# A recommender's embedding look-up on TensorE: ids brought in by broadcast DMA, and a tenth table

## The chip, the cores and the metric

The kernel runs on one core of a Trainium2 chip. The metric is the device time of one execution in microseconds (us). A measurement is the median of several runs.

## The reference

For each of 512 samples, 26 embedding rows of 128 numbers are looked up, one from each table. With the dense features they make 27 vectors; all 351 dot products of two different ones, together with the dense features (twice), go through a perceptron of 607, 512, 256 and 1.

```python
e = jnp.stack([tbl_0[ids[:, 0]], ..., tbl_25[ids[:, 25]]], axis=1)
combined = jnp.concatenate([dense_features[:, None, :], e], axis=1)
interactions = jnp.einsum('bnd,bmd->bnm', combined, combined)
z = jnp.concatenate([dense_features, interactions[:, _TRIU_I, _TRIU_J]], axis=1)
h = jnp.concatenate([z, r_dense_features], axis=1)
h = jnp.maximum(h @ W_top1 + b_top1, 0.0)
h = jnp.maximum(h @ W_top2 + b_top2, 0.0)
y = h @ W_top3
```

Nine tables have 1,000 rows, nine have 1,250, seven have 12,500 and one has 125,000; all numbers are float32.

## The kernel before

**Two ways to look up.** The nine tables of 1,000 rows (LOOKUP and LAST, L23) are looked up for all 512 samples by TensorE: a table, on 125 partitions with 8 chunks of rows each, is multiplied with a one-hot matrix of its ids. The other 17 tables are gathered by GpSimd from HBM, one indirect DMA for each table and tile of 128 samples, 68 in all (L311), in six groups a tile of 4, 4, 4, 3, 1 and 1 tables (gather_groups, L42). Gathered rows lie by sample and have to be transposed by TensorE (group, L374; L379) and copied out of PSUM into x_all (L260) by VectorE or ScalarE, as the list BY_V says (L119). The buffer emb holds two tiles, so a gather for tile t waits for the transposes of the same group of tile t-2 (L309).

**One look-up.** SP loads a table in two DMAs, of 112 and 13 partitions (load_table, L273), into a ring of five. The ids of all nine tables come as a [9, 512] tile (L280), are cast (L490), and TensorE spreads one row of them over 128 partitions of a PSUM bank by a matmul (spread_ids, L344; L348), three look-ups ahead. Four banks serve as `want` (L245). VectorE compares the bank with the row numbers for six of the eight chunks in two instructions (L502); ScalarE makes the other two chunks as relu(1 - |id - row|) (L579, L586). The table is split into a rounded part, copied by ScalarE (L584, s_part0), and the rest, subtracted by VectorE (L506, s_part1), so that two passes of float32r matmuls, 16 a look-up (L358), give the value. ScalarE copies the result out of one of two banks (L591), which the look-up after next waits for (L352).

**After the look-ups**, for each of four tiles: a Gram matrix for each sample (L395, 128 pairs of weight load and matmul in four parts q), transposes by VectorE (L529, nine a tile), zt (L406) and its copy (L264), layer 1 from pairs (L427) and from dense features (L419), layer 2 (L443) and layer 3 (L452). The weights are loaded by SP behind the last table.

**Order.** The order of all this is a list written out by hand in steps (L55). TensorE, VectorE and ScalarE each walk through the same list and do their part of each step, so it sets the order of each engine's queue. VectorE and ScalarE prepare look-up i+3 at the step of look-up i. SP and GpSimd have programs of their own (L269, L297).

Of the kernel before, what the change touches and what calls it, by code (L numbers as in the profile page):

```python
# [22 lines left out]
LOOKUP = [0, 16, 17, 19, 20, 21, 25, 5]  # L23
LAST = 11
# [30 lines left out]
def steps(lookups):  # L55

    after_lookup = {
        2: [("group", 0, 0)],
        3: [("group", 0, 1)],
        4: [("group", 0, 2)],  # L60
        5: [("group", 0, 3)],
        7: [("group", 0, 4), ("group", 0, 5)],
        8: [("inputs", 0, 0), ("inputs", 0, 1)],
# [9 lines left out]
    def half(t, h):  # L73
        return [("layer1", t, 2 * h), ("layer1", t, 2 * h + 1)]
# [4 lines left out]
    def behind(t):  # L79
        return [("layer2", t - 1, 0), ("layer2", t - 1, 1), ("dense", t, 0), ("layer3", t - 1, 0)]  # L80

    order += groups(1, 0) + gram(0, groups(1, 1), groups(1, 2), groups(1, 3), [("dense", 0, 0)])
    order += groups(1, 4, 5) + groups(2, 0) + [("zt", 0, 0)] + groups(2, 1)
    order += gram(1, half(0, 0), half(0, 1), groups(2, 2), behind(1)) + [("zt", 1, 0)] + groups(2, 3, 4, 5)
    order += gram(2, half(1, 0), half(1, 1), groups(3, 0), behind(2)) + [("zt", 2, 0)] + groups(3, 1, 2)
    order += half(2, 0) + groups(3, 3, 4, 5) + gram(3, half(2, 1), [], [], behind(3)) + [("zt", 3, 0)]
    return order + half(3, 0) + half(3, 1) + [("layer2", 3, 0), ("layer2", 3, 1), ("layer3", 3, 0)]


def build(nc, dense, ids, lookup_ids, tables, W1, W1_pairs, b1, W2, b2, W3, out):  # L90
# [20 lines left out]
    RING = 3  # L111
    TABLES = 5
# [5 lines left out]
    uses = [step for step in STEPS if step[0] in ("inputs", "group", "zt")]  # L118
    BY_V = [("inputs", 0, 0)] + [("group", t, g) for t, g in ((0, 0), (0, 2), (1, 1), (1, 3), (2, 1), (2, 3), (3, 1), (3, 3))]  # L119
    COPIED_BY = ["V" if use in BY_V else "A" for use in uses]  # L120
    NC = K1 + K2 + K2
    assert N % NCH == 0 and N <= QUAD and TABLES <= NL and RCH[:-1] == [RMIN] * (NL - 1) and CH <= P and K1 == 4 and PACKS == QUAD and K2 == 2 and TILES == 4 and NG == 6
    assert all(c * RP == tables[f].shape[0] for c, f in zip(RCH, LOADED))

    with ExitStack() as ctx:  # L125
# [16 lines left out]
        row = sb("row", [P, len(KINDS), RMAX], F32)  # L142
# [18 lines left out]
        y = ids_i[0:1, :].bitcast(F32)  # L161
# [5 lines left out]
        mm_ps = banks("mm_ps", 2)  # L167

# [9 lines left out]
        s_ids = sem("s_ids")  # L178
        s_ids_r = sem("s_ids_r")
        s_pick = sem("s_pick")  # L180
        s_x0 = sem("s_x0")
        s_row = sem("s_row")
        s_want = sem("s_want")
# [85 lines left out]
        def _(sp):  # L269
# [3 lines left out]
            def load_table(o):  # L273
                if o >= TABLES:
                    sp.wait_ge(s_part1, o - TABLES + 1)
# [41 lines left out]
        def _(pe):  # L317
# [5 lines left out]
            def inputs():  # L323
                u = tr_use("inputs", 0, 0)
                pe.wait_ge(s_dense, 16)
                tr_free(u)
                for t in range(TILES):
                    last = nc.tensor.transpose(tr_ps[u % 2][:, t * P:(t + 1) * P], dense_sb[:, t, :], ident[:])
                last.then_inc(s_tr, 1)

            def columns():
                u = tr_use("inputs", 0, 1)
                pe.wait_ge(s_small, 48)
                tr_free(u)
# [341 lines left out]
```

## Time and profile before

| | |
|---|---|
| median of 3 runs | 116.71 us (115.43 to 117.43) |
| the profiled execution's own time | 116.66 us |
| its span, first to last instruction | 113.7 us |
| mean granted TensorE clock | 0.969 of full speed |
| busy: PE (TensorE) | 97.3 us (86%) |
| busy: POOL (GpSimd) | 70.6 us (62%) |
| busy: DVE (VectorE) | 63.3 us (56%) |
| busy: ACT (ScalarE) | 53.5 us (47%) |
| moved by DMA | 11.44 MB |

PE is TensorE's matmuls and PEld its weight loads, which overlap them; SP is the engine that only issues DMAs. Busy shares are of the whole span. A float32 matmul stands in the trace as two records. The mean of a group of PE records also holds the time queued behind others, so matmul costs are better read from stretches of the timeline. Some matmul records can be missing. L with a number is a line of the kernel.

### The profile page before, as it was taken

The numbers are of one execution on the slowest core, as the hardware profiler recorded it, in microseconds if no ns is written. First come the engines' busy times: TensorE is split into PE (matmuls) and PEld (weight loads), VectorE is DVE, ScalarE is ACT, GpSimd is POOL, SyncE is SP. The second block draws the span as 40 slices with busy tenths as digits, with TensorE's granted clock in tenths as the row PEclk, the third lists the DMA queues.
The fourth block names the chain that finished last, engine by engine and source line by source line (L and its number), as shares of the span: only waits on it lengthen the run. The fifth ranks groups of instructions, "written<-read, shape, count | busy, mean of one in ns | idle before, by whom it ended". The sixth has DMA issues, their size and how long they took to land.

```text
span 113.7 us, 3368 instructions
## 1 busy us (share of the span) xinstructions
PE 97.3 (86%) x1481; PEld 77.6 (68%) x1481; DVE 63.3 (56%) x91; ACT 53.5 (47%) x83; POOL 70.6 (62%) x75
## 2 busy tenths in 40 slices
PE   4949999999959999958995999869997935999792
PEld 4626767768636888846873888738896814997780
DVE  5399999999999999641264221811026230036110
ACT  4199999999996693642116003150221402012121
POOL 2777778788787786877777776777777660000000
PEclk9999999999999999996799999999999999599999
DMA  2999999999996111112211222122222110000000
GB/s 41 249 272 232 235 256 242 239 222 249 262 230 187 50 49 46 46 46 58 63 52 46 72 56 53 46 68 53 52 62 53 52 46 23 6 6 0 0 0 1
DMA packets 5876, 11.44 MB, mean 101 GB/s; under 512 B 1973, under 2 KB 3005, under 8 KB 5862
## 3 DMA queue, kind: packets, MB, share of 16 engines
q1 hardware_dynamic: 3686, 6.77, 24.6%
q0 software_dynamic: 2176, 4.46, 16.0%
q8 instruction: 11, 0.18, 0.6%
q14 instruction: 3, 0.02, 0.1%
HBM read 11.23 MB, written 0.00 MB: 99 GB/s over the span
## 4 chain that ended last, share of the span: by engine, by line
PE 58%; POOL 20%; issue 9%; DVE 4%; ACT 3%; DMA 2%; POOLq 1%; ACTq 0%
PE mm_ps L358 32%; POOL emb L311 20%; PE gram_ps L395 6%; PE tr_ps L379 6%; PE mm_ps L427 5%; DVE zf L529 2%; PE mm_ps L321 2%; DMA emb<-in_tbl,idx 2%; PE gram_ps L348 2%; PE l_ps L443 2%; PE l_ps L348 2%; ACT apart L579 1%; POOLq L125 1%; PE l_ps L452 1%; DVE x_all L511 1%
## 5 line engine op out<-in xcount | busy, mean ns | idle before, releaser
L311 POOL DMA_INDIRECT emb<-in_tbl,idx x68 | 69.8, 1026 | 22.1 <-issue 19.8
L358 PE MATMUL mm_ps<-hot_ring,part_ring 125*128 125x512 f32 x144 | 37.7, 412 | 1.4 <-ACT part_ring L584 1.4
L358 PEld LDWEIGHTS mm_ps<-hot_ring,part_ring 125*128 125x128 f32 x144 | 27.1, 195 | 9.0 <-ACT part_ring L584 2.2
L529 DVE STREAM_TRANSPOSE zf<-gram_ps 128x96 f32<-128x96 f32 x36 | 10.2, 283 | 17.6 <-PE gram_ps L395 16.5
L379 PE MATMUL tr_ps<-ident,emb 128*128 128x128 f32 x68 | 12.4, 296 | 7.6 <-DMA emb<-in_tbl,idx 3.3
L502 DVE TENSOR_TENSOR hot_ring<-gram_ps,row 125x1536 fp32r<-125x1536 f32 x10 | 17.1, 1750 | 1.4 <-PE l_ps L348 1.3
L260 ACT COPY x_all<-tr_ps 128x128 f32<-128x128 f32 (+2 forms) x16 | 8.4, 545 | 15.3 <-PE tr_ps L379 15.2
L379 PEld LDWEIGHTS tr_ps<-ident,emb 128*128 128x128 f32 x68 | 8.1, 146 | 10.6 <-issue 5.7
L395 PE MATMUL gram_ps<-x_all 128*32 128x27 f32 x1024 | 14.3, 201 | 1.2 <-ACT x_all L260 1.0
L395 PEld LDWEIGHTS gram_ps<-x_all 128*32 128x32 f32 x1024 | 12.0, 117 | 4.4 <-issue 1.7
L427 PE MATMUL mm_ps<-zt,w1z 126*128 126x128 f32 x96 | 13.8, 300 | 0.6 <-ACT zt L264 0.6
L591 ACT COPY x_all<-mm_ps 128x512 f32<-128x512 f32 x9 | 10.8, 1202 | 6.3 <-PE mm_ps L358 6.2
L502 DVE TENSOR_TENSOR hot_ring<-l_ps,row 125x1536 fp32r<-125x1536 f32 x8 | 13.6, 1747 | 0.0
L427 PEld LDWEIGHTS mm_ps<-zt,w1z 126*128 126x128 f32 x96 | 12.5, 209 | 1.0 <-ACT zt L264 0.8
L260 DVE COPY x_all<-tr_ps 128x512 f32<-128x512 f32 (+1 forms) x8 | 5.1, 640 | 11.8 <-PE tr_ps L379 11.8
L506 DVE TENSOR_TENSOR part_ring<-table_ring,part_ring 125x1024 fp32r<-125x1024 f32 x9 | 10.9, 1213 | 0.0
L608 ACT ACTIVATE h<-mm_ps,cols 128x128 f32<-128x128 f32 x8 | 2.5, 364 | 17.5 <-PE mm_ps L427 17.5
L586 ACT ACTIVATE hot_ring<-apart 125x1024 fp32r<-125x1024 f32 x9 | 9.7, 1078 | 0.0
L584 ACT CAST part_ring<-table_ring 125x1024 fp32r<-125x1024 f32 x9 | 9.5, 1060 | 0.0
L443 PE MATMUL l_ps<-h,w 128*128 128x128 f32 x64 | 8.1, 280 | 0.0
L536 DVE TENSOR_SCALAR h<-mm_ps,cols 128x128 f32<-128x128 f32 x8 | 2.4, 347 | 10.2 <-PE mm_ps L427 10.2
L443 PEld LDWEIGHTS l_ps<-h,w 128*128 128x128 f32 x64 | 7.5, 192 | 0.1
(39 smaller groups left out, 53.5 us busy)
## 6 DMA issues: line engine op xcount, KB each, us to landing
table_ring<-in_tbl SPq DMA_DIRECT2D x9, 448.0 KB
emb<-in_tbl,idx POOLq DMA_INDIRECT x68, 3.1
w1z<-in_W_pairs SPq DMA_DIRECT2D x1, 756.0 KB
w<-in_W_top SPq DMA_DIRECT2D x1, 512.0 KB, 11.7
table_ring<-in_tbl SPq DMA_DIRECT2D x9, 52.0 KB
dense_sb<-in_r_dense_features SPq DMA_DIRECT2D x1, 256.0 KB, 4.1
w1a<-in_W_top SPq DMA_DIRECT2D x1, 256.0 KB, 4.8
w1d<-in_W_top SPq DMA_DIRECT2D x1, 256.0 KB, 7.2
```

What stands on the lines that cost most here:

```text
L260: return copy(xt[:, t * P:(t + 1) * P, f:f + n], tr_ps[tr_use("group", t, g) % 2][:, 0:n * P].rearrange("p (f s) -> p s f", f=n))
L311: nc.gpsimd.indirect_dma_start(out=emb[:, t % 2, COL[f], :], out_offset=None, in_=tables[f], in_offset=bass.IndirectOffsetOnAxis(ap=idx[:, ...
L358: last = nc.tensor.matmul(mm_ps[o % 2][:, 0:B], part(o, k)[:, c * D:(c + 1) * D], hot(o, c, c + 1), start=(c == 0 and k == 0), stop=(c == ...
L379: last = nc.tensor.transpose(tr_ps[u % 2][:, i * P:(i + 1) * P], emb[:, t % 2, COL[f], :], ident[:])
L395: last = nc.tensor.matmul(gram_ps[j * QUAD:(j + 1) * QUAD, i * QUAD:i * QUAD + N], x_all[:, s * N:s * N + QUAD], xt[:, s, :], start=True, ...
L427: last = nc.tensor.matmul(layer1_ps(m), w1z[:, k, m * P:(m + 1) * P], zt[:, k, :], start=False, stop=(k == NCH - 1), skip_group_check=True)
L443: last = nc.tensor.matmul(layer2_ps(m), w2[:, k, m * P:(m + 1) * P], h1[:, k, :], start=(k == 0), stop=(k == K1 - 1))
L502: nc.vector.tensor_tensor(hot(o, lo, hi), want(o)[0:RP, :].unsqueeze(1).to_broadcast(shape), row[0:RP, k, lo:hi].unsqueeze(2).to_broadcast ...
L506: nc.vector.tensor_tensor(part(o, 1), table(o), part(o, 0).bitcast(F32), ALU.subtract).then_inc(s_part1, 1)
L529: nc.vector.transpose(zf[:, :, end - QUAD:end], gram[:, c:c + NCH, :]).then_inc(s_zf, 1)
L586: nc.scalar.activation(hot(o, c, c + BY_ACT), apart[:], ACT.Relu, bias=1.0, scale=-1.0).then_inc(s_hot_act, 1)
L591: nc.scalar.copy(xt[:, :, LOADED[o] + 1], mm_ps[o % 2][:, 0:B]).then_inc(s_lcopy, 1)
```

## The change

- LAST becomes table 18, with 1,250 rows, so 10 chunks on each of 125 partitions; table 11 moves into LOOKUP. Ten tables are looked up by TensorE, and 16 gathered in five groups of 4, 4, 4, 3 and 1: 64 gathers.
- The ids of a look-up come by a DMA of its own, which writes one row of 512 ids on 125 partitions of `want`, a ring of four in SBUF (int32). ScalarE issues the first three ahead of all else, SP the others between the tables, each from the fifth on behind a wait for the buffer.
- The row numbers for VectorE's compare lie in a PSUM bank. Transposed dense features and bias columns go to the Gram's banks, early, and are copied by steps of their own (inputs_copy after look-up 6).
- The subtraction is done in two halves. The order per table is compare, half, compare, half (for the first table both compares first). TensorE waits for each half on its own.
- ScalarE copies a table's rounded part first, ahead of the copy of the look-up's result, and makes its two chunks after both.
- The order after the look-ups is new: dense parts of layer 1 in two steps, zt ahead of layer 3, other places of groups and of layer 1. Three steps of 8, 4 and 2 matmuls of the identity (keep_warm) stand between the last groups and in the last Gram.

```diff
-LOOKUP = [0, 16, 17, 19, 20, 21, 25, 5]
-LAST = 11
+LOOKUP = [0, 16, 17, 19, 20, 21, 25, 5, 11]
+LAST = 18
...
-        2: [("group", 0, 0)],
-        3: [("group", 0, 1)],
-        4: [("group", 0, 2)],
-        5: [("group", 0, 3)],
-        7: [("group", 0, 4), ("group", 0, 5)],
-        8: [("inputs", 0, 0), ("inputs", 0, 1)],
+        1: [("inputs", 0, 0), ("columns", 0, 0)],
+        3: [("group", 0, 0)],
+        4: [("group", 0, 1)],
+        5: [("group", 0, 2)],
+        6: [("inputs_copy", 0, 0)],
+        7: [("group", 0, 3)],
+        8: [("group", 0, 4)],
...
+    order += groups(1, 0)
+    order += gram(0, groups(1, 1), dense(0, 0), dense(0, 1), groups(1, 2, 3, 4))
+    order += [("zt", 0, 0)]
+    order += gram(1, layer1(0, 0, 1), layer1(0, 2, 3), groups(2, 0), layer2(0) + dense(1, 0, 1))
+    order += [("zt", 1, 0), ("layer3", 0, 0)] + groups(2, 1, 2) + layer1(1, 0) + groups(2, 3, 4)
+    order += gram(2, layer1(1, 1), layer1(1, 2), layer1(1, 3), layer2(1) + dense(2, 0, 1))
+    order += [("zt", 2, 0), ("layer3", 1, 0)] + groups(3, 0) + layer1(2, 0, 1) + groups(3, 1) + layer1(2, 2, 3)
+    order += groups(3, 2) + [("warm", 3, 8)] + groups(3, 3) + [("warm", 3, 4)] + groups(3, 4)
+    order += gram(3, dense(3, 0), dense(3, 1), [("warm", 3, 2)], layer2(2) + [("layer3", 2, 0), ("zt", 3, 0)])
+    return order + layer1(3, 0, 1, 2, 3) + layer2(3) + [("layer3", 3, 0)]
...
+    WANTS = 4
...
+    BY_V = [("group", t, g) for t, g in ((0, 3), (0, 4), (1, 1), (2, 1), (2, 3), (3, 1), (3, 3))]
...
-        ids_i = sb("ids_i", [NL, B], I32)
-        ids_r = sb("ids_r", [NL, B], F32R)
-        pick = sb("pick", [NL, NL, P], F32R)
+        want = sb("want", [RP, WANTS, B], I32)
...
+        row = l2_ps[1][:, 0:len(KINDS) * RMAX].rearrange("p (k c) -> p k c", k=len(KINDS))
+        dense_tr = gram_ps[:, 0:B]
+        cols_tr = gram_ps[:, BANK:BANK + NC]
...
-        def want(o):
-
-            return [gram_ps[:, 0:BANK], gram_ps[:, BANK:2 * BANK], l2_ps[0][:], l2_ps[1][:]][o % 4]
+        def half_cut(o):
+
+            return [0, RCH[o] // 2 * D, RCH[o] * D]
+
+        def load_want(engine, o):
+
+            engine.dma_start(want[:, o % WANTS, :], lookup_ids[o].partition_broadcast(RP)).then_inc(s_want[o], 16)
...
+                    sp.wait_ge(s_part1, 2 * (o - TABLES + 1))
...
-            sp.dma_start(ids_i[:], lookup_ids).then_inc(s_ids, 16)
...
+                if WANTS - 1 <= o + 1 < NL:
+                    if o + 1 >= WANTS:
+                        sp.wait_ge(s_hot, 2 * (o + 1 - WANTS + 1))
+                        sp.wait_ge(s_apart, BY_ACT * (o + 1 - WANTS + 1))
+                    load_want(sp, o + 1)
...
            def lookup(o):
                 if o >= 2:
                     pe.wait_ge(s_lcopy, o - 1)
-                for k, made in enumerate((s_part0, s_part1)):
-                    pe.wait_ge(made, o + 1)
+                for k in range(2):
                     for c in range(RCH[o]):
                         if k == 0:
+                            if c == 0:
+                                pe.wait_ge(s_part0, o + 1)
                             one_hot_made(o, c)
+                        elif c * D in half_cut(o):
+                            pe.wait_ge(s_part1, 2 * o + 1 + half_cut(o).index(c * D))
                         last = nc.tensor.matmul(mm_ps[o % 2][:, 0:B], part(o, k)[:, c * D:(c + 1) * D],
                                                 hot(o, c, c + 1), start=(c == 0 and k == 0),
                                                 stop=(c == RCH[o] - 1 and k == 1))
-                    if k == 0 and o + 3 < NL:
-                        spread_ids(o + 3, want(o + 3)).then_inc(s_want, 1)
                 last.then_inc(s_look, 1)
...
+            def keep_warm(t, n):
+
+                pe.wait_ge(s_h2a, t - 1)
+                for _ in range(n):
+                    nc.tensor.matmul(l2_ps[1][:, P:2 * P], ident[:], ident[:], start=True, stop=True)
...
+            def compare(o, i):
+                k, lo, hi = KINDS.index(RCH[o]), hot_cut(o)[i], hot_cut(o)[i + 1]
+                shape = [RP, hi - lo, B]
+                nc.vector.tensor_tensor(hot(o, lo, hi), want[:, o % WANTS, :].unsqueeze(1).to_broadcast(shape),
+                                        row[0:RP, k, lo:hi].unsqueeze(2).to_broadcast(shape),
+                                        ALU.is_equal).then_inc(s_hot, 1)
+
+            def second_part(o, i):
+                lo, hi = half_cut(o)[i], half_cut(o)[i + 1]
+                if i == 0:
+                    dve.wait_ge(s_part0, o + 1)
+                nc.vector.tensor_tensor(part(o, 1)[:, lo:hi], table(o)[:, lo:hi], part(o, 0)[:, lo:hi].bitcast(F32),
+                                        ALU.subtract).then_inc(s_part1, 1)
 
             def build(o):
-                dve.wait_ge(s_want, o + 1)
-                if o > 0:
-                    dve.wait_ge(s_apart, BY_ACT * (o + 1))
+
+                if o == 0:
+                    dve.wait_ge(s_row, 1)
+                dve.wait_ge(s_want[o], 16)
                 if o >= RING:
                     dve.wait_ge(s_look, o - RING + 1)
-                k, cuts = KINDS.index(RCH[o]), hot_cut(o)
-                for lo, hi in zip(cuts, cuts[1:]):
-                    shape = [RP, hi - lo, B]
-                    nc.vector.tensor_tensor(hot(o, lo, hi), want(o)[0:RP, :].unsqueeze(1).to_broadcast(shape),
-                                            row[0:RP, k, lo:hi].unsqueeze(2).to_broadcast(shape),
-                                            ALU.is_equal).then_inc(s_hot, 1)
-                dve.wait_ge(s_part0, o + 1)
-                nc.vector.tensor_tensor(part(o, 1), table(o), part(o, 0).bitcast(F32), ALU.subtract).then_inc(s_part1, 1)
+                if o == 0:
+                    compare(o, 0)
+                    compare(o, 1)
+                    second_part(o, 0)
+                    second_part(o, 1)
+                else:
+                    compare(o, 0)
+                    second_part(o, 0)
+                    compare(o, 1)
+                    second_part(o, 1)
...
+            def first_part(o):
+                act.wait_ge(s_table[o], 32)
+                if o >= RING:
+                    act.wait_ge(s_look, o - RING + 1)
+                nc.scalar.copy(part(o, 0), table(o)).then_inc(s_part0, 1)
...
+            for o in range(WANTS - 1):
+                load_want(act, o)
             for o in range(RING):
                 build(o)
             for what, t, i in STEPS:
-                if what == "lookup":
+                if what == "lookup" and i + RING < NL:
+                    first_part(i + RING)
                     lookup_copy(i)
-                    if i + RING < NL:
-                        build(i + RING)
-                elif what == "inputs" and i == 1:
+                    distance(i + RING)
+                    one_hot(i + RING)
+                elif what == "lookup":
+                    lookup_copy(i)
+                elif what == "columns":
                     columns_copy()
```

## Rows read from the trace of the kernel before

**Rows 1.** The page: DMA busy tenths in 40 slices (2.84 us each), GB/s; shares of the chain

```profile
DMA  2999999999996111112211222122222110000000
GB/s 41 249 272 232 235 256 242 239 222 249 262 230 187 50 49 46 46 46 58 63 52 46 72 56 53 46 68 53 52 62 53 52 46 23 6 6 0 0 0 1
...
PE mm_ps L358 32%; POOL emb L311 20%; PE gram_ps L395 6%; PE tr_ps L379 6%; PE mm_ps L427 5%; DVE zf L529 2%; PE mm_ps L321 2%; DMA emb<-in_tbl,idx 2%; PE gram_ps L348 2%; PE l_ps L443 2%; PE l_ps L348 2%; ACT apart L579 1%; POOLq L125 1%; 
```

**Rows 2.** The chain that ended last, in order of time: start us, us, what

```profile
15.49 0.43 PE gram_ps L348
15.92 3.85 PE mm_ps L358 x16
...
92.28 2.47 DMA emb<-in_tbl,idx
...
111.92 0.25 ACT ids_i L621
```

**Rows 3.** Groups of instructions, each shape apart: busy us, mean ns; idle before

```profile
L502 DVE TENSOR_TENSOR hot_ring<-gram_ps,row 125x1536 fp32r<-125x1536 f32 x10 | 17.1, 1750 | 1.4 <-PE l_ps L348 1.3
...
L506 DVE TENSOR_TENSOR part_ring<-table_ring,part_ring 125x1024 fp32r<-125x1024 f32 x9 | 10.9, 1213 | 0.0
L591 ACT COPY x_all<-mm_ps 128x512 f32<-128x512 f32 x9 | 10.8, 1202 | 6.3 <-PE mm_ps L358 6.2
...
L584 ACT CAST part_ring<-table_ring 125x1024 fp32r<-125x1024 f32 x9 | 9.5, 1060 | 0.0
...
L490 DVE CAST ids_r<-ids_i 9x512 fp32r<-9x512 int32 x1 | 0.4, 415 | 0.7 <-DMA ids_i<-in_lookup_ids 0.7
```

**Rows 4.** Timeline: VectorE from 12 to 24 us, and ScalarE's first copy of a table

```profile
13.20 1.21 DVE L506 TENSOR_TENSOR part_ring<-table_ring,part_ring 125x1024 fp32r<-125x1024 f32 x1
...
17.66 1.21 DVE L506 TENSOR_TENSOR part_ring<-table_ring,part_ring 125x1024 fp32r<-125x1024 f32 x1
...
22.13 1.21 DVE L506 TENSOR_TENSOR part_ring<-table_ring,part_ring 125x1024 fp32r<-125x1024 f32 x1
...
6.39 1.04 ACT L584 CAST part_ring<-table_ring 125x1024 fp32r<-125x1024 f32 x1
```

**Rows 5.** Timeline of all engines from 40 to 75 us: the first Gram matmuls

```profile
52.57 1.08 PE L395 MATMUL gram_ps<-x_all 128*32 128x27 f32 x64
```

**Rows 6.** The tile idx: the gathers' durations, first and last start

```profile
L311 POOL DMA_INDIRECT emb<-in_tbl,idx x68: 940/944/1820, 3.0 to 92.3; - x68
```

**Rows 7.** Timeline of GpSimd from 12 to 24 us: gathers on their own

```profile
13.41 1.82 POOL L311 DMA_INDIRECT emb<-in_tbl,idx  x1 [0.30 <-issue]
...
18.03 1.67 POOL L311 DMA_INDIRECT emb<-in_tbl,idx  x1 [0.30 <-issue]
...
22.50 1.66 POOL L311 DMA_INDIRECT emb<-in_tbl,idx  x1 [0.30 <-issue]
```

**Rows 8.** Busy time of each engine in stretches, granted clock, DMA share, GB/s

```profile
core 0: us, PE busy (x) PEld busy (x) DVE busy (x) ACT busy (x) POOL busy (x), PEclk, DMA share, GB/s
3.50:4.50 1.00, 0.97 (x4) 0.65 (x3) 0.43 (x2) 0.00 (x0) 0.70 (x2) 1.00 0.99 368
12.00:24.00 12.00, 12.00 (x53) 9.05 (x52) 12.00 (x9) 12.00 (x16) 9.70 (x8) 1.00 1.03 238
52.50:112.20 59.70, 50.71 (x1292) 43.02 (x1291) 17.43 (x54) 13.36 (x32) 30.97 (x33) 0.95 0.16 40
```

**Rows 9.** Waits of TensorE from 52 to 113 us: us, times, longest

```profile
PE tr_ps L379 <- DMA emb<-in_tbl,idx: 3.3, 4, 1.6
```

**Rows 10.** Timeline of TensorE from 75 to 114 us: layers 1 and 2, a lone group

```profile
75.46 0.30 PE L379 MATMUL tr_ps<-ident,emb 128*128 128x128 f32 x1 [0.29 <-issue]
...
80.12 1.60 PE L427 MATMUL mm_ps<-zt,w1z 126*128 126x128 f32 x12
...
83.97 2.05 PE L443 MATMUL l_ps<-h,w 128*128 128x128 f32 x16
...
96.31 2.93 PE L427 MATMUL mm_ps<-zt,w1z 126*128 126x128 f32 x12
```

More of the change, by code:

```diff
@@ L71, in gram, with layer1, dense, layer2 @@
         return [step for q in range(4) for step in [("gram", t, q)] + list(between[q])]
-    def half(t, h):
-        return [("layer1", t, 2 * h), ("layer1", t, 2 * h + 1)]
+    def layer1(t, *which):
+        return [("layer1", t, m) for m in which]
+    def dense(t, *which):
+        return [("dense", t, h) for h in which]
     def groups(t, *which):
         return [("group", t, g) for g in which]
[L79 to L87, printed above, removed]
+    def layer2(t):
+        return [("layer2", t, 0), ("layer2", t, 1)]
+    order += groups(1, 0)
[8 more added lines that the diff above has]
+    return order + layer1(3, 0, 1, 2, 3) + layer2(3) + [("layer3", 3, 0)]
 def build(nc, dense, ids, lookup_ids, tables, W1, W1_pairs, b1, W2, b2, W3, out):
@@ L116, in build @@
     STEPS = steps(NL)
[L118 to L119 removed]
+    uses = [step for step in STEPS if step[0] in ("group", "zt")]
+    BY_V = [("group", t, g) for t, g in ((0, 3), (0, 4), (1, 1), (2, 1), (2, 3), (3, 1), (3, 3))]
     COPIED_BY = ["V" if use in BY_V else "A" for use in uses]
     NC = K1 + K2 + K2
[L122 removed]
+    assert N % NCH == 0 and N <= QUAD and TABLES <= NL and RCH[:-1] == [RMIN] * (NL - 1) and CH <= P and K1 == 4 and PACKS == QUAD and K2 == 2 and TILES == 4 and NG == 5
     assert all(c * RP == tables[f].shape[0] for c, f in zip(RCH, LOADED))
@@ L177, in build @@
         s_out = sem("s_out")
-        s_ids = sem("s_ids")
-        s_ids_r = sem("s_ids_r")
-        s_pick = sem("s_pick")
         s_x0 = sem("s_x0")
         s_row = sem("s_row")
-        s_want = sem("s_want")
+        s_want = [sem(f"s_want{o}") for o in range(NL)]
+        s_inputs = sem("s_inputs")
+        s_columns = sem("s_columns")
+        s_dense_t = sem("s_dense_t")
+        s_cols = sem("s_cols")
         s_table = [sem(f"s_table{o}") for o in range(NL)]
@@ L408, in zt_chunks, with layer1_dense @@
                 last.then_inc(s_tr, 1)
-            def layer1_dense(t):
-                if t == 0:
+            def layer1_dense(t, h):
+                if t == 0 and h == 0:
                     pe.wait_ge(s_w1sum, 1)
-                    tr_copied(tr_use("inputs", 0, 0))
+                    pe.wait_ge(s_dense_t, 1)
                     pe.wait_ge(s_lcopy, NL)
+                elif h == 0:
+                    pe.wait_ge(s_h1v, 2 * t)
                 else:
-                    pe.wait_ge(s_h1v, 2 * t)
                     pe.wait_ge(s_h1a, 2 * t)
-                for m in range(K1):
+                for m in range(h * K1 // 2, (h + 1) * K1 // 2):
                     nc.tensor.matmul(layer1_ps(m), w1a[:, m * P:(m + 1) * P], dense_t[:, t * P:(t + 1) * P],
@@ L479, in _ @@
                     layer3(t)
+                elif what == "warm":
+                    keep_warm(t, i)
         @block.vector
@@ L555, in _ @@
                     build(i + RING)
-                elif what == "inputs" and i == 0:
+                elif what == "inputs_copy":
                     inputs_copy()
```

75 lines of the change are left out of this document (32 added, 43 removed).

## The prediction

> **What bounds the kernel now.** I read the page first. Its busy times put TensorE at 86%, but the busy share is an average over two stages with different limits, and the shares of the chain of waits beside them [rows 1] name both: the look-up of nine tables up to about 50 us, where the chain is almost wholly look-up matmuls (L358, 32% of the span), and then GpSimd's gathers (20%). The same chain in order of time [rows 2] ends the gathers with a landing at 94.75 us, behind which stand 17.4 us of work for the last tile.
>
> The look-up stage has two engines nearly level. A look-up on TensorE is 16 matmuls in 3.85 us, plus the one that spreads a later row of ids, 0.43 us [rows 2], and now and then a group of transposes. VectorE does two compares and a subtraction per table; in its timeline the subtractions start at 13.20, 17.66 and 22.13 us, so one table takes it 4.47 us with no idle time between [rows 4]. TensorE never waits long for it, but VectorE has no slack either. The first Gram matmul of tile 0 starts at 52.57 us [rows 5], and from there to the end of the last copy (111.92 + 0.25 = 112.17 us) [rows 2] it is 59.6 us. Call the first moment G: before it stands the look-up, behind it four tiles of work.
>
> The gathers: the first starts at 3.0, the last at 92.3 us [rows 6], so 67 pitches in 89.3 us. In the timeline of GpSimd the pitch is 1.25 us (median 0.94 of work, 0.30 of issue) except that a gather takes 1.66 or 1.82 us when it starts while a subtraction runs: 13.41 within 13.20 to 14.41, 18.03 within 17.66 to 18.87, 22.50 within 22.13 to 23.34 [rows 4, 7]. 67 x 1.25 = 83.8, so these delays are 5.5 us in all.
>
> **The change, part by part.** The sum is made against the profiled execution: 116.66 us, with a span of 113.7; the last copy ends at 112.17, so 4.5 us lie behind that copy and outside the span. The median of the runs shown is 116.71, the same within 0.1%.
>
> *A tenth table, VectorE.* A compare of 1,536 elements takes 1.75 us and a subtraction of 1,024 takes 1.21 [rows 3]: 1.05 ns an element and 0.14 us fixed, of which 0.08 overlaps the next instruction, as the pitch of 4.47 shows. Halving the subtraction makes two of 0.60 instead of one of 1.13: +0.07, so 4.54 us a table. The tenth has 10 chunks: two compares of 2,048 elements (2.20 each) and two halves of 640 (0.73): 5.87. All ten: 9 x 4.54 + 5.87 = 46.7 us. The compare with ids in SBUF as int32 and its rows in PSUM is in no row; now too it has one operand in each memory, only exchanged, so I take the same 1.75. Bounds: the cast of the ids, the one row with an int32 source, does 512 elements in 0.415 us [rows 3], or 0.81 ns each and 1.24 us for a compare; the subtraction, with both operands in SBUF, 1.18 ns each and 1.82 us. That is 1.0 us a table less, or 0.1 more.
>
> *Spreading by matmul goes.* Six times 0.43 us leave TensorE's path between look-ups [rows 2], and the four at the start go. This gains nothing where VectorE is the limit; it makes TensorE 3.85 against VectorE's 4.54. What is late next is VectorE, then the loads.
>
> *Ids by broadcast.* Each table now needs 125 rows of 2 KB, 250 KB, written by DMA: 2.5 MB more, beside 5.1 MB of tables, 0.26 of dense features and the gathers. What the DMA engines can do: with the first table nearly alone they moved 368 GB/s, 23 for each of 16 engines; with tables and gathers together 238 GB/s at a busy share of 1.0, so 14.9 each [rows 8]. Before, they are full until 37 us and then a fifth busy [rows 1], so the added 2.5 MB would fit into the look-up stage if all 16 share it. But do they? The kernel cuts each table's 125 rows into 112 and 13 (L271 to L278), 112 being a multiple of 16; the broadcast is one load of 125 rows, uncut. If its rows go in equal shares, 125 allows 5 engines with 25 rows each, and not 16. No row of this trace shows how many engines a load uses. I take the 5, as the explicit cut of the tables is the nearest thing. Then each of the five carries, up to the last table, 10 x 25 x 2 KB = 512 KB of ids, 9 x 31 + 39 = 320 KB of tables, 16 of dense: 848 KB, and 4 KB more for each gather, 3.1 KB/us. At 23 KB/us from 2.2 us on this ends at (51 + 848)/19.9 = 45 us; at 14.9 at (33 + 848)/11.8 = 75 us. In the first 15 us all engines are behind (14.9: 190 KB done); after that eleven of them have little, and the five run nearer to the rate alone. With 21.5: (322 + 658)/18.4 = 53 us. I take 53.
>
> The Trainium skill, "DMA: Bandwidth & Descriptors", section "Why a DMA increments its semaphore by 16 and not by 1", says that such a DMA runs on the largest number of engines up to 16 that divides the slowest dimension of both its sides, with 100 partitions on 10 engines as its example. By that rule 125 partitions run on 5, and the time is the forecast's; without it, it is rival B's. No row here shows the number.
>
> *Who waits for the last table.* ScalarE now runs the copy of table o+3 ahead of the copy of look-up o, so a late table also holds back the copy that the look-up after next needs (two banks). From the landing of the tenth table: its copy 1.04 x 10/8 = 1.3 [rows 3], copy of look-up 6 1.2 [rows 3], look-up 8 3.8, look-up 9 20 x 0.24 = 4.8, its copy 1.2: 12.3 us. G = 53 + 12 = 65 in round numbers. VectorE alone would allow: first ids at about 7 + 46.7 + 2.9 (16 matmuls behind the last compare, less one half-subtraction) + 1.3 = 58; it is hidden. The inputs' copies on VectorE (1.17 + 0.69), now ahead of the last two look-ups, hide behind the late tables; without that cover they cost 1.9 us before G. Weights are queued behind the tenth table on SP: 1 MB is needed 10 us later, and lands in about 4.
>
> *Gathers.* 63 pitches: 78.8 us. Twenty halves of 0.60 to 0.73 us meet a start half as often and hold it half as long each: 10 x 0.3 = 3.0 us instead of 5.5. Last start at 3.0 + 78.8 + 3.0 = 84.8, landing 2.5 later at 87. TensorE needs it at G + 41 = 106: no limit any more. Four gathers less are worth 5 us there and nothing here. The buffers of tile 2 are released by group 4 after look-up 8 (about 59 us), its gather being due at 64: no new stall.
>
> *After G.* 59.6 us before. Gone: the waits for gathers, 3.3 us [rows 9], and the slow clock in tile 3, where 12 matmuls of layer 1 take 2.93 instead of 1.60 us [rows 10], 1.3, as nothing makes TensorE wait there now. Added: 14 matmuls to keep warm. They were to fill waits for gathers; with no such waits they are on the path. Such a matmul is of layer 2's size, whose 8 matmuls (16 records) take 2.05 us [rows 10], some of it overlap with the next: 0.24 each, 3.3 us (lower bound nothing, if TensorE waited anyway). The group of one table that goes (three times behind G) held TensorE 0.30 us each time [rows 10]: 0.9. The order inside the Gram parts moves the same work; zt ahead of layer 3 saves nothing at the end, since both wait for VectorE's transposes. 59.6 - 3.3 - 1.3 + 3.3 - 0.9 = 57.4.
>
> Sum: 65 + 57.4 = 122.4, plus the 4.5 us behind the last copy: 126.9 us. Forecast 126.9.
>
> **The rivals.** *B: the broadcasts spread over all 16 engines.* For it: no row shows otherwise, and there is room behind 37 us [rows 1]. At the start 1.3 MB (ids of three tables, ids for gathers, first table) must pass at 0.24 MB/us: table 0 lands at 2.2 + 5.4, and 0.8 that I allow for its completion, = 8.4, its copy ends 9.3, and from there VectorE needs 1.2 + 8 x 4.54 + 5.87 = 43.4: 52.7. Behind it 2.9 + 1.3: G = 56.9, end 114.3, time 118.8. *C: faster.* B's spread, first table as early as before (ScalarE copied it from 6.39 us on [rows 4]), G = 54.9, and the new order closes the hand-offs: in the window from 52.5 to 112.2 us TensorE is busy for 50.7 of 59.7 [rows 8], so 9.0 are idle, of which 3.3 are the gathers' [rows 9]; were 3.5 of the other 5.7 gone, 54.9 + 53.9 + 4.5 = 113.3. It decides from G at 56 or less. Against it: most of those gaps stand behind VectorE's nine transposes per tile, which stay. *D: the five engines stay at 14.9*, or reading one row 125 times is slower still: 75 + 12 + 57.4 + 4.5 = 149.
>
> **How the numbers follow.** A measurement of this kernel can tell about 2% from no change: under 114.4 or over 119.0. Forecast, five engines: 0.58, with its own range 120 to 138 (landing at 45 gives 58 + 57.4 + 4.5 = 120, as VectorE then decides). B: 0.24, mostly within 2%. C: 0.10. D: 0.08. Faster 0.10; same 0.20; slower 0.70. The range leaves out C's lower half and D: 114.5 to 138.
>
> **What would show it.** Right: ScalarE's copies of tables and VectorE's compares with idle time ended by DMA; TensorE's first Gram matmul near 65 us; DMA busy share around 0.3 to 0.5 for long, with low GB/s; no waits for gathers in tile 3; 14 warm matmuls in 3.3 us. Wrong: compares back to back at 4.54 us a table (B), G below 57, or gathers still last in tile 3, which would turn the warm matmuls into cover.

## The result, and the profile after

Over four executions the changed kernel takes 133.56 us in the median (131.26 to 135.93), the kernel before beside it 116.69 (115.43 to 117.43). The ratio is 1.1335, with a 95% interval of 1.1136 to 1.1535: slower, by 13%. The ratio leaves out executions over 1.5% slower than the fastest of their kernel, the medians don't; so the ratio stands for some 132 us where the median says 133.56. The profiled execution took 132.32 us.

First the page of the kernel after: how busy the DMA engines are, in tenths, in 40 slices of 3.26 us; the GB/s moved; and the shares of the chain of waits that ended last. They answer to [rows 1].

```profile
DMA  2999775866986999844212212122000000000000
GB/s 48 217 278 230 182 212 165 237 193 178 233 229 184 257 260 239 219 148 144 75 40 65 57 49 65 45 64 59 3 5 5 0 5 0 5 5 0 0 5 1
...
PE 40%; DMA 23%; DVE 21%; issue 7%; ACT 4%; SPq 2%
```

The loads have become 23% of the chain; before, DMA appears in it only with 2%, the last gather, while the gathers' 20% on GpSimd is gone. And the loads last to the 18th slice, 59 us, not to 37. More bytes alone (14.37 MB) would fill the slices with nines; here many of them stand at 5 to 8 while something waits.

The same chain in order of time (start us, us, what) shows the two loads, and what stands behind the second; it answers to [rows 2].

```profile
4.30 14.53 DMA table_ring<-in_tbl
...
18.85 1.05 ACT part_ring L606
...
41.12 15.50 DMA table_ring<-in_tbl
...
56.64 0.03 ACT part_ring L606
...
57.80 1.17 ACT x_all L636
...
59.02 3.93 PE mm_ps L370 x16
...
63.06 4.59 PE mm_ps L370 x20
...
69.09 0.92 PE gram_ps L407 x51
```

The second table is on its way for 14.5 us, the tenth for 15.5. Behind the tenth, the first Gram matmul, G, comes at 69.09 us, where before it stands at 52.57 [rows 5]. The last copy ends at 128.94, so 59.85 us lie behind G (59.6 before), and 3.4 behind that copy.

The waits name the same place: of each line for its releaser, us, times, longest.

```profile
ACT part_ring L606 <- DMA table_ring<-in_tbl: 11.7, 6, 6.0
PE mm_ps L370 <- ACT part_ring L606: 10.5, 2, 7.9
DVE part_ring L519 <- ACT part_ring L606: 7.6, 4, 5.1
```

ScalarE waits for tables, and VectorE and TensorE wait for ScalarE. To see when, read VectorE's timeline (start us, us, the instruction; in brackets the idle time before it), which answers to [rows 4].

```profile
19.93 0.69 DVE L519 TENSOR_TENSOR part_ring<-table_ring,part_ring 125x512 fp32r<-125x512 f32 x1 [5.09 <-ACT part_ring L606]
...
24.47 0.69 DVE L519 TENSOR_TENSOR part_ring<-table_ring,part_ring 125x512 fp32r<-125x512 f32 x1
...
29.00 0.69 DVE L519 TENSOR_TENSOR part_ring<-table_ring,part_ring 125x512 fp32r<-125x512 f32 x1
...
57.93 0.83 DVE L519 TENSOR_TENSOR part_ring<-table_ring,part_ring 125x640 fp32r<-125x640 f32 x1 [0.68 <-ACT part_ring L606]
...
60.87 0.82 DVE L519 TENSOR_TENSOR part_ring<-table_ring,part_ring 125x640 fp32r<-125x640 f32 x1
```

VectorE's idle time is at the two ends of the look-up stage. Between them VectorE goes at 4.53 us a table (24.47 to 29.00) without a pause. The windows say it in one line each (window, its length, then busy time of each engine with its instructions, granted clock, DMA share, GB/s).

```profile
12.00:24.00 12.00, 8.03 (x23) 5.87 (x24) 6.91 (x7) 5.93 (x8) 9.24 (x10) 0.92 0.70 189
24.00:48.00 24.00, 21.54 (x95) 16.67 (x95) 24.00 (x23) 22.22 (x28) 18.53 (x18) 0.97 0.82 223
48.00:60.00 12.00, 8.31 (x37) 6.34 (x36) 10.98 (x9) 9.98 (x13) 9.13 (x10) 1.00 0.77 200
```

Compare the first with [rows 8]: the same 12 to 24 us at a share of 1.03 and 238 GB/s before, and 0.70 and 189 now, though the second table's load is late until 18.85. The DMA engines as a group have time to spare and the load is late all the same, which is what a load spread over few of them looks like. From 24 to 48 us VectorE is busy all the time.

### The profile page after: what moved, and what is told of

Its sections match the earlier page's. It is cut to its first block, busy times and chain, and to the rows that moved or that the text cites. A ratio compares the mean times of both kernels' runs of the same rounds, so it can differ in the third digit from the quotient of the medians.

```text
span 130.5 us, 3453 instructions
## 1 busy us (share of the span) xinstructions
PE 100.3 (77%) x1515; PEld 83.0 (64%) x1515; DVE 67.1 (51%) x101; ACT 58.8 (45%) x85; POOL 64.6 (50%) x72
## 2 busy tenths in 40 slices
DMA packets 7185, 14.37 MB, mean 110 GB/s; under 512 B 1979, under 2 KB 3011, under 8 KB 7170
## 4 chain that ended last, share of the span: by engine, by line
PE 40%; DMA 23%; DVE 21%; issue 7%; ACT 4%; SPq 2%
DMA table_ring<-in_tbl 23%; DVE hot_ring L511 11%; PE mm_ps L440 10%; PE gram_ps L407 10%; PE mm_ps L370 7%; DVE zf L560 6%; PE tr_ps L389 5%; DVE part_ring L519 4%; PE l_ps L474 3%; PE mm_ps L432 2%; PE l_ps L466 2%; PE tr_ps L418 2%; ACT x_all L275 1%; PE l_ps L457 1%; ACT x_all L636 1%
## 5 line engine op out<-in xcount | busy, mean ns | idle before, releaser
L330 POOL DMA_INDIRECT emb<-in_tbl,idx x64 | 63.8, 997 | 25.2 <-issue 18.6
L370 PE MATMUL mm_ps<-hot_ring,part_ring 125*128 125x512 f32 x164 | 43.5, 421 | 18.0 <-ACT part_ring L606 10.5
L370 PEld LDWEIGHTS mm_ps<-hot_ring,part_ring 125*128 125x128 f32 x164 | 32.2, 202 | 27.8 <-ACT part_ring L606 11.2
L511 DVE TENSOR_TENSOR hot_ring<-want,l_ps 125x1536 fp32r<-125x1536 int32 (+1 forms) x20 | 35.9, 1802 | 5.5 <-DMA want<-in_lookup_ids 5.5
L519 DVE TENSOR_TENSOR part_ring<-table_ring,part_ring 125x512 fp32r<-125x512 f32 (+1 forms) x20 | 13.9, 700 | 7.6 <-ACT part_ring L606 7.6
L606 ACT CAST part_ring<-table_ring 125x1024 fp32r<-125x1024 f32 (+1 forms) x10 | 10.7, 1067 | 12.2 <-DMA table_ring<-in_tbl 11.7
L616 ACT ACTIVATE apart<-want,minus_row 125x512 f32<-125x512 int32 x20 | 13.3, 716 | 3.6 <-DMA want<-in_lookup_ids 3.6
L275 ACT COPY x_all<-tr_ps 128x512 f32<-128x512 f32 (+2 forms) x13 | 7.7, 599 | 12.6 <-PE tr_ps L389 12.6
L389 PE MATMUL tr_ps<-ident,emb 128*128 128x128 f32 x64 | 10.2, 277 | 1.9 <-issue 1.9
L622 ACT ACTIVATE hot_ring<-apart 125x1024 fp32r<-125x1024 f32 x10 | 10.6, 1061 | 0.3
L275 DVE COPY x_all<-tr_ps 128x384 f32<-128x384 f32 (+2 forms) x7 | 4.0, 590 | 11.4 <-PE tr_ps L389 11.4
```

The source lines that it names most:

```text
L275: return copy(xt[:, t * P:(t + 1) * P, f:f + n], tr_ps[tr_use("group", t, g) % 2][:, 0:n * P].rearrange("p (f s) -> p s f", f=n))
L330: nc.gpsimd.indirect_dma_start(out=emb[:, t % 2, COL[f], :], out_offset=None, in_=tables[f], in_offset=bass.IndirectOffsetOnAxis(ap=idx[:, ...
L370: last = nc.tensor.matmul(mm_ps[o % 2][:, 0:B], part(o, k)[:, c * D:(c + 1) * D], hot(o, c, c + 1), start=(c == 0 and k == 0), stop=(c == ...
L389: last = nc.tensor.transpose(tr_ps[u % 2][:, i * P:(i + 1) * P], emb[:, t % 2, COL[f], :], ident[:])
L511: nc.vector.tensor_tensor(hot(o, lo, hi), want[:, o % WANTS, :].unsqueeze(1).to_broadcast(shape), row[0:RP, k, lo:hi].unsqueeze(2).to_broa ...
L519: nc.vector.tensor_tensor(part(o, 1)[:, lo:hi], table(o)[:, lo:hi], part(o, 0)[:, lo:hi].bitcast(F32), ALU.subtract).then_inc(s_part1, 1)
```

## The experiments

All times are medians of several executions against the kernel before on the same chip (116.44 us, 116.1 and 116.11 for the three groups of runs), but for one run of a single execution, which is named. They start from the kernel after unless said otherwise.

**128 rows.** The broadcasts write 128 partitions instead of 125. Nothing reads the three more.

```diff
-        want = sb("want", [RP, WANTS, B], I32)
+        want = sb("want", [P, WANTS, B], I32)
...
-            engine.dma_start(want[:, o % WANTS, :], lookup_ids[o].partition_broadcast(RP)).then_inc(s_want[o], 16)
+            engine.dma_start(want[:, o % WANTS, :], lookup_ids[o].partition_broadcast(P)).then_inc(s_want[o], 16)
...
```

> The broadcast of a row of ids goes to 128 partitions instead of 125, the last three unused; nothing else differs from the changed kernel. Theory (125 rows run on five DMA engines, 128 on all sixteen): no wait for ids or tables behind the first table, VectorE back to back, first Gram matmul near 57 us instead of 69.1, time 118 to 121. Rival (it is the 2.5 MB as such, or the reading of one 2 KB row over and over): 2% more bytes, so 132 to 134 as before the edit.

Measured: 121.0 us (120.47 to 121.66), ratio 1.0405 (1.0337 to 1.0474). More bytes, and 12.6 us less by the medians, 9.3 points of the ratio, which are 10.8 us. First its windows, then its VectorE timeline.

```profile
12.00:24.00 12.00, 10.62 (x44) 8.18 (x43) 10.87 (x11) 10.98 (x14) 9.05 (x10) 1.00 1.05 244
24.00:48.00 24.00, 21.99 (x98) 16.98 (x97) 24.00 (x21) 23.39 (x30) 18.42 (x19) 1.00 1.05 227
48.00:60.00 12.00, 10.23 (x86) 8.07 (x85) 9.60 (x11) 7.74 (x9) 9.26 (x10) 1.00 0.63 157
```

```profile
14.00 0.69 DVE L519 TENSOR_TENSOR part_ring<-table_ring,part_ring 125x512 fp32r<-125x512 f32 x1 [1.13 <-ACT part_ring L606]
...
53.86 0.81 DVE L519 TENSOR_TENSOR part_ring<-table_ring,part_ring 125x640 fp32r<-125x640 f32 x1
```

The DMA engines are full again, 1.05 in 12 to 24 us and in 24 to 48 us, where it was 0.70 and 0.82. The subtraction for the second table starts at 14.00 instead of 19.93, which is 5.9 us earlier, and the last at 53.86 instead of 60.87, 7.0 earlier. G is at 59.67 instead of 69.09, 9.4 earlier (near 57 was expected; the second table is still a little late here). So of the price of the five engines 5.9 us arise at the start, 1.1 at the last tables on VectorE, and 2.4 between VectorE's end and G. Behind G there are 1.2 more, to which we come below: 10.6 in all, and the two profiled executions are 10.7 apart (132.32 and 121.66).

The pages also show over how many engines a broadcast is spread. Queue q10 carries only ScalarE's three broadcasts; its row gives packets, MB and share. First the kernel after, then this one:

```profile
q10 hardware_dynamic: 390, 0.77, 2.5%
q10 hardware_dynamic: 432, 0.79, 2.4%
```

That is 130 packets a load for 125 rows, and 144 for 128 rows. The traces have one packet of 2 KB for each row, and 5 and 16 packets of 4 bytes besides. One such small packet for each engine that takes part is my reading of them; it gives 5 engines and 16. The trace names no engine.

**100 and 25 rows.** The same 125 rows in two loads of 100 and 25.

```diff
-            engine.dma_start(want[:, o % WANTS, :], lookup_ids[o].partition_broadcast(RP)).then_inc(s_want[o], 16)
+            for lo, hi in ((0, 100), (100, RP)):
+                engine.dma_start(want[lo:hi, o % WANTS, :], lookup_ids[o].partition_broadcast(hi - lo)).then_inc(s_want[o], 16)
```

> The broadcast in two loads, of 100 and of 25 partitions. Theory (number of engines is the largest that divides the rows, from the lowest engine on): ten and five engines, so the five carry 15 rows a table instead of 25, 636 KB up to the last table instead of 848: last table near 42 to 45 us, where VectorE decides again, time 120 to 124. Rival (the bytes as such): no gain, 132 to 134; one load more in each step, so rather more.

Measured: 129.02 us (126.31 to 129.34), 4.5 less than after, G at 65.58, the tenth table's copy at 53.2 us. It lies between the two, as its rows do if 100 go in ten shares and 25 in five, and the packets say the same, 140 a load, which is 125 + 10 + 5:

```profile
q10 hardware_dynamic: 420, 0.77, 2.8%
```

Bytes and destination are those of the kernel after, so it is the way in which the rows are shared out that costs. But the size was missed: 120 to 124 us was expected, with the last table at 42 to 45, and it came some 8 us later. The five fullest engines carry 636 KB here, so by the prediction's sum 15.6 KB/us each with the gathers (an estimate), less than in the kernel after. Near that, 14.9, is what each moved in [rows 8] with all engines busy, and the busy share from 24 to 48 us is 0.96 here, against 0.82. That the engines slow each other down would fit this; it wasn't tried.

**No warm matmuls.** The three steps of 8, 4 and 2 are left out; the output is the same, since they only keep TensorE going.

```diff
-    order += groups(3, 2) + [("warm", 3, 8)] + groups(3, 3) + [("warm", 3, 4)] + groups(3, 4)
-    order += gram(3, dense(3, 0), dense(3, 1), [("warm", 3, 2)], layer2(2) + [("layer3", 2, 0), ("zt", 3, 0)])
+    order += groups(3, 2) + groups(3, 3) + groups(3, 4)
+    order += gram(3, dense(3, 0), dense(3, 1), [], layer2(2) + [("layer3", 2, 0), ("zt", 3, 0)])
```

> The changed kernel without its 14 warm matmuls. Theory (no wait for gathers is left to fill, so they stand on the path): 3.3 us less, 129 to 130.5. Rival (they keep the clock up in the last tile and pay for themselves): same time or more, with a granted clock that falls in the last 20 us earlier than it does with them.

Measured: 130.06 us (129.09 to 131.27), ratio 1.1178 (1.107 to 1.1286), against 1.1335 (1.1136 to 1.1535): 1.6 points, 1.8 us, which the intervals alone don't separate. In the profiled executions 56.2 instead of 59.85 us lie behind G; 1.6 of these 3.6 us are the last layer 1 at a lower clock, below. The steps themselves, in TensorE's timeline of the kernel after:

```profile
107.41 1.95 PE L474 MATMUL l_ps<-ident 128*128 128x128 f32 x16
...
109.52 1.06 PE L474 MATMUL l_ps<-ident 128*128 128x128 f32 x8
...
115.00 0.71 PE L474 MATMUL l_ps<-ident 128*128 128x128 f32 x4
```

Together 3.7 us busy, and no wait for a gather beside them. They are a cost on the path. Nor do they hold the clock: with them the last layer 1 takes 4.53 us here, without them 2.94. Of the six profiled kernels that have them, three took 4.5 us there (this one, nine tables, row numbers in SBUF), and of the seven without them none. With one profiled execution each, that doesn't show that they lower the clock.

**The result's copy first.** ScalarE copies look-up i's result ahead of the rounded part of table i + 3.

```diff
-                    first_part(i + RING)
                     lookup_copy(i)
+                    first_part(i + RING)
```

> The changed kernel with ScalarE's copy of look-up o put ahead of its copy of table o+3 again. Theory (a late table holds back a copy that has nothing to do with it, and with that the look-up after next): look-up 8 no longer waits for the tenth table, first Gram matmul 2.5 to 3 us earlier, 129 to 130.5. Rival (VectorE behind the same late table sets the pace, the copy is no matter): within 0.7 us of the changed kernel.

Measured: 131.7 us (129.55 to 133.56), ratio 1.1228 (1.1109 to 1.1348), which the interval doesn't separate from 1.1335 (1.1136 to 1.1535). From the tenth table's copy to G there are 11.0 us instead of 12.45, but in its profiled execution that copy stands at 59.5 instead of 56.64 us, so G came at 70.42, 1.3 us later and not 2.5 to 3 earlier as expected. Inconclusive: how much the hold-back costs stays open here.

This kernel's ScalarE timeline shows something else, the pace of the loads by itself: from the fifth table on every copy of a table waits for its load.

```profile
32.57 1.06 ACT L606 CAST part_ring<-table_ring 125x1024 fp32r<-125x1024 f32 x1 [1.39 <-DMA table_ring<-in_tbl]
...
53.72 1.05 ACT L606 CAST part_ring<-table_ring 125x1024 fp32r<-125x1024 f32 x1 [0.74 <-DMA table_ring<-in_tbl]
59.45 1.27 ACT L606 CAST part_ring<-table_ring 125x1280 fp32r<-125x1280 f32 x1 [0.76 <-DMA table_ring<-in_tbl]
```

Five tables land in 26.88 us, 5.38 each, where VectorE needs 4.54.

**The tenth table alone**, in the kernel before: its queues, its order and its spreading by matmul.

```diff
-LOOKUP = [0, 16, 17, 19, 20, 21, 25, 5]
-LAST = 11
+LOOKUP = [0, 16, 17, 19, 20, 21, 25, 5, 11]
+LAST = 18
...
-        7: [("group", 0, 4), ("group", 0, 5)],
-        8: [("inputs", 0, 0), ("inputs", 0, 1)],
+        7: [("group", 0, 4)],
+        9: [("inputs", 0, 0), ("inputs", 0, 1)],
...
```

> The kernel before with the tenth table alone (table 18 looked up by TensorE, 64 gathers, five groups; ids still spread by matmul, the rest of the order kept; the inputs' step one look-up later, behind the last). Theory (VectorE sets the look-up, TensorE the rest): the table costs VectorE 5.7 us before the first Gram matmul, which moves to about 58.5; behind it the gathers' waits (3.3), the slow clock (1.3) and three lone groups (0.9) go: 58.5 + 54.1 + 4.5 = 117, no change. Rival (the gathers set the end): four fewer take 5 us off the last landing, 112.

Measured: 117.95 us (117.35 to 118.88), ratio 1.0217 (1.0139 to 1.0295). G is at 58.07, 5.5 us later, and the end of the last copy at 113.98, 1.8 later: the table costs its time before G, and two thirds of it come back behind G, where TensorE's 3.3 us of waits for gathers [rows 9] are gone and its layer 1 at the lower clock (2.93 us [rows 10]) takes 1.60.

**Nine tables with everything else**, 128 rows: the tenth table alone undone.

> The changed kernel with 128-row broadcasts and nine tables instead of ten (68 gathers, six groups). Theory: the first Gram matmul comes 5.9 us earlier than with ten (59.7 to 53.8), tile 3 now waits a little for gathers so that a part of the warm matmuls is covered: 115 to 117, 4 to 6 us under the 121.0 of ten tables. Rival (what is left of the loss lies in the new order behind the look-ups): 119 or more.

Measured: 119.27 us (117.05 to 121.1), ratio 1.0184 (1.0108 to 1.026). The expectation was missed. I had thought that with G at 53.8 the last tile would wait for gathers again, so that the warm matmuls would fill a wait. G came at 55.10. Among TensorE's waits from 55 to 118 us there is none for a gather, with warm matmuls of 1.95, 1.06 and 0.71 us on the path and 3.4 us of waits that the profile puts down to issue, and in its profiled execution the last layer 1 at the lower clock:

```profile
109.64 4.57 PE L440 MATMUL mm_ps<-zt,w1z 126*128 126x128 f32 x24 [0.57 <-ACT zt L279]
```

**Nine tables, no warm matmuls, another start** (128 rows): SP issues the loads of two more tables' ids between the first tables, and ScalarE issues only the first.

```diff
             load_table(0)
+            load_want(sp, 1)
+            load_table(1)
+            load_want(sp, 2)
...
-                load_table(o)
+                if o > 1:
+                    load_table(o)
...
-            for o in range(WANTS - 1):
-                load_want(act, o)
+            load_want(act, 0)
```

> As the nine-table kernel, without warm matmuls, and with the start in another order: ids of table 0 from ScalarE, then on SP table 0, ids 1, table 1, ids 2, and only then the dense features. Theory: the start gains about 2 us (first subtraction at 8.7 instead of 9.9, no wait for table 1), and the end is then set by the last gather: 113 to 115, under the kernel before. Rival (early waits are absorbed later): as the nine-table kernel within 1 us.

Measured: 115.45 us over ten executions (113.59 to 117.27), ratio 0.9876 (0.9812 to 0.994). G is at 53.26, and now TensorE does wait for gathers, 1.0 us, as the first starts at 5.9 us and the last at 91.7. The chain that ended last is GpSimd's again:

```profile
POOL 57%; issue 19%; PE 11%; DMA 7%; DVE 3%; ACT 1%; POOLq 1%
```

**Ten tables, no warm matmuls, that start** (128 rows): the same with the tenth table.

> Ten tables, 128-row broadcasts, no warm matmuls, the start in the new order. Theory: 121.0 less 3.3 for the matmuls and 2.3 for the start: 115 to 116. Rival (early waits are absorbed, warm matmuls keep the clock): 119 or more.

Measured: 117.82 us (117.51 to 120.22), ratio 1.0162 (1.0087 to 1.0237): about 2 us over what I expected. G is at 58.33, and 56.0 us lie behind it. I had taken the warm matmuls and the start as written for worth more than they are. Against the 128 rows alone it is 2.4 points, 2.8 us. In the profiled executions 1.3 us stand before G and 2.6 behind it, and the last layer 1 takes 2.94 us in both, so there the 2.6 are the warm matmuls'.

**Row numbers in SBUF** (128 rows, one execution): the compare's second operand is moved out of PSUM.

```diff
-        row = l2_ps[1][:, 0:len(KINDS) * RMAX].rearrange("p (k c) -> p k c", k=len(KINDS))
+        row_sb = sb("row_sb", [P, len(KINDS), RMAX], F32)
+        row = row_sb[:]
...
```

> 128-row broadcasts, ten tables, with the row numbers of VectorE's compare in SBUF instead of PSUM, so that it has two operands in SBUF. Theory (a gather that starts while VectorE runs with two SBUF operands waits for its end, as beside the subtractions): nearly every gather of the look-up stage waits up to 1.7 us, the last one starts 15 us or more later than in the 128-row kernel (87.4), and the time goes from 121.0 to over 126. Rival (only the subtraction does that, for its output or type): gathers and time as with the rows in PSUM.

Measured: 129.62 us. GpSimd's timeline (the idle time before each in brackets), which answers to [rows 7]:

```profile
17.39 1.97 POOL L331 DMA_INDIRECT emb<-in_tbl,idx  x1 [0.30 <-issue]
...
19.66 1.96 POOL L331 DMA_INDIRECT emb<-in_tbl,idx  x1 [0.30 <-issue]
...
21.93 1.97 POOL L331 DMA_INDIRECT emb<-in_tbl,idx  x1 [0.31 <-issue]
```

From 17 to 49 us VectorE now holds up every gather: 2.27 us of pitch instead of 1.25, with the compare itself unchanged at 1.75 us. G stays (59.27 us), but the last gather starts at 104.9 instead of 87.4, and TensorE waits 4.7 us for gathers. That both operands of VectorE's instruction lie in SBUF is what counts here. The Trainium skill, "SBUF — State Buffer", section "SBUF: two separate sides", says that VectorE and GpSimd share a pair of ports by an exclusive lock, and that a VectorE operation with two SBUF inputs takes it against a GpSimd operation that reads SBUF; the 1.97 us agree.

**Nine tables, ids for the gathers ahead of all else** (128 rows, no warm matmuls): ScalarE issues no broadcast any more, SP issues the first behind the load of the gathers' ids.

```diff
+            load_want(sp, 0)
             load_table(0)
             load_want(sp, 1)
...
-            load_want(act, 0)
```

> As the nine-table kernel without warm matmuls and with the new start, but the first ids are loaded by SP too, behind the gathers' ids, so nothing shares the DMA engines with those. Theory (the gathers' ids land late because the broadcasts run beside them, 5.8 instead of 3.0 us, and the last gather sets the end): first gather near 3.2 us, 1.5 to 2.5 us less, 113 to 114. Rival (TensorE's own work sets the end by now): as without this edit, 115.5.

Measured: 115.39 us (112.98 to 118.97); the executions scatter over 6 us, too wide to tell it from the one before (115.45), so the 1.5 to 2.5 us expected aren't shown. The gathers do move: the first starts at 3.0 us instead of 5.9, the last at 88.3 instead of 91.7, and TensorE has no wait for them behind G. But G is at 54.98 instead of 53.26 in the profiled executions.

**The same with the result's copy first**, as in the fourth experiment.

> The same with ScalarE's copy of look-up o ahead of its copy of table o+3. Theory (TensorE waits 3.3 us in all for that copy during the look-ups, but VectorE sets their pace): within 0.7 us of the kernel without this edit. Rival (those waits add up on the path): 1 us or more less.

Measured: 114.06 us (112.74 to 115.49), ratio 0.9829 (0.976 to 0.9898), the fastest of all, 1.7% under the kernel before, though still within 2%. It is 1.3 us under the run before, more than the 0.7 expected; with that run's scatter this doesn't settle that the order of the copies does it. Its profiled execution has G at 53.15 and the clock at 1.0 throughout.

## Why the prediction was right, and where it was off

The direction and the cause were right: slower, by the five engines. The forecast was 126.9 us in a range of 114.5 to 138; measured were 132.32 in the profiled execution and 133.56 in the median. The rival B, sixteen engines with G at 56.9 and 118.8 us, was built by the 128 rows: 121.0 us with G at 59.67. So the path by which the time grew is shown; that the sum came within 7 us is in part luck, as its main term, the landing, was a choice between 45 and 75 us.

*From change to time in steps of the ratio.* The tenth table alone brings 1.0217. With all else of the change, but broadcasts on 128 rows, another start and no warm matmuls, it is 1.0162, so the other edits, these three apart, change nothing that the intervals tell from none. Warm matmuls and the start as written bring 1.0405. The 125 rows bring 1.1335.

*Five engines.* Right. The row to see it by is the busy share of 0.70 at 12 to 24 us where it was 1.03 [rows 8] and comes back to 1.05 with 128 rows. The Trainium skill's rule in "DMA: Bandwidth & Descriptors", by which 125 partitions run on five engines, 128 on sixteen and 100 on ten, agrees with the times in their order: 133.56, 129.02 and 121.0 us. The 5, 15 and 16 small packets a load agree with it too.

*When the tenth table lands.* Forecast 53 us; ScalarE's copy, which ends a wait for it, starts at 56.64. This is the step that was mis-sized, and in it the rate of the five engines. I had taken 14.9 KB/us for each up to 15 us and 21.5 behind that, 19.9 in the mean. In fact 848 KB from 2.2 to 56.6 us are 15.6 KB/us, and 18.7 with the gathers' 3.1. The late pace, with the result's copy first, is to be set against the 21.5: 50 KB of ids and 31 of a table in 5.38 us are 15.1, and 18.2 with the gathers. All are estimates that suppose five equal shares. My reason for the higher rate, that five engines left alone by the others come near the rate alone, 23, held only in part. Nor is the rate one number: with 100 and 25 rows the same sum gives 15.6, so what sets it stays open.

*Where the late loads are felt.* In my sum only the last table counted. In fact the second is late first: that costs VectorE 5.9 us against 128 rows. Behind it VectorE, at 4.53 us a table, is busy for 24 us while the loads fall back at 5.4, as three buffers of parts and ScalarE's lead over it cover this; then the lead is used up and the last tables are late again, for 1.1 us more on VectorE. The sum came out near because, as I read it, the landing of the last table decides whichever way the idle time before is shared out: with the result's copy first every table from the fifth on is waited for.

*From the tenth table to G.* Forecast 12.3 us, measured 12.45 (56.64 to 69.09), and by the steps named: the copy of the part, 1.26, holds back the copy of look-up 6 at 57.80, look-up 8 starts behind it at 59.02, and look-up 9 ends at 67.65. With 128 rows VectorE's last subtraction and G are 5.81 us apart (53.86 and 59.67), here 8.22 (60.87 and 69.09), so the path through ScalarE's copy is 2.4 us longer than VectorE's own. That changing the order of the copies would win them back was tried and not shown.

*VectorE.* Right where it could be read: 4.54 us a table forecast, 4.53 measured, first compare at 7.01 (about 7 forecast).

*After G.* Forecast 57.4, measured 59.85 us. The waits for gathers went, as forecast. The slow clock left the place where I had counted 1.3 us for its end [rows 10], as 12 matmuls of layer 1 take 1.50 us there, but it came back in the last layer 1. In the window of the last layer 1 the granted clock is 0.81, a mean of stretches at 2.4 GHz and at half of that, and its 24 matmuls take 4.53 us, against 2.94 with 128 rows:

```profile
119.00:128.00 9.00, 7.39 (x47) 6.68 (x47) 1.46 (x5) 1.72 (x5) 0.00 (x0) 0.81 0.01 2
```

```profile
112.12 2.94 PE L440 MATMUL mm_ps<-zt,w1z 126*128 126x128 f32 x24 [0.57 <-ACT zt L279]
```

This is 1.6 us, and it isn't tied to one kernel: nine tables and the row numbers in SBUF had it too, 4.57 us each. The warm matmuls were put at 3.3 us; their records are 3.72 busy, and taking them out is worth 2.6 behind G. The forecast also had no term for TensorE's waits for issue: 3.2 and 1.9 us behind G, of which up to 1.45 at one place (75.44 us), against 1.1 before. They and the clock are more than the 2.4 us of the miss; where the rest comes back isn't worked out.

*Gathers.* The delays were right: 63 pitches from 7.5 to 89.5 us leave 82.0 - 78.8 = 3.2 us, forecast 3.0 [rows 6]. The start was not: I left it at 3.0 us, and it was 7.5. The load of the gathers' ids runs beside the broadcasts; without them beside it the first gather starts at 3.0. It cost nothing here, as TensorE needs the last gather only at some 110 us, but with nine tables and G at 53 it is a limit.

*Behind the last copy* 3.4 us instead of 4.5; this took 1.1 off.

The terms, in us: the landing +3.6, the way to G +0.2 and rounding +0.3 (69.1 against 65), after G +2.4, the end -1.1, together 5.4: 126.9 and 132.3 us.

## What to carry to other kernels

Before a broadcast or a load becomes part of a pipeline, look at its partition count: here 125 rows cost 10.8 us more than 128, with fewer bytes, and a wider destination whose last rows nobody reads is a small edit. Read DMA's busy share and the waits together: a share of 0.70 with a load outstanding for 14 us meant unevenly filled engines here, not too many bytes. And work put in to fill a wait, such as warm matmuls, should be priced by whether the wait still exists after the rest of the change; here it had gone.

## What the runs showed of the hardware that was not expected

SP's issue of a load, mostly 0.3 to 0.5 us, takes 4 to 5 us at places where loads are backed up. In SP's timeline of the kernel after:

```profile
10.76 4.20 SPq L292 DMA_DIRECT2D table_ring<-in_tbl  x1
...
42.89 4.97 SPq L310 DMA_DIRECT2D w<-in_W_top  x1
```

At 10.76 us it is the fifth table's load, and all that SP still has to issue waits behind it. With 128 rows no issue of SP's takes over 0.9 us. That the queue is full is my reading; no row names it, and it wasn't tried by itself.

One small load suffers with the large ones: GpSimd waited 6.0 us for the gathers' ids, and its first gather started at 7.5 us instead of 3.0 [rows 6], at 5.7 with the broadcasts on 128 rows. The gathers' groups:

```profile
L330 POOL DMA_INDIRECT emb<-in_tbl,idx x64: 940/944/1505, 7.5 to 89.5; - x64
```

TensorE pauses for up to 1.45 us with nothing to wait for that the profile shows, at the ends of the look-ups and in the first Gram parts. Behind G these waits are 5.1 us in all in the kernel after and 5.9 with ten tables, 128 rows and the other start, but 1.1 before and 0.9 with nine tables and the other start. What it waits for was not tried.
